# An axial-attention block on one core: the second branch's weight products move from the prologue into phases 0 to 2, and the tail gets a third input buffer

### What does this kernel compute?

```python
def _mha(x, qw, qb, kw, kb, vw, vb, pw, pb, rel):
    q = _conv1x1(qw, qb, x)...; k = _conv1x1(kw, kb, x)...; v = _conv1x1(vw, vb, x)...   # heads split
    att = jnp.einsum('bhndi,bhndj->bhnij', q, k) * HD ** (-0.5)
    att = jax.nn.softmax(att + bias[None, None], axis=-1)
    out = jnp.einsum('bhnij,bhndj->bhnid', att, v)
    return _conv1x1(pw, pb, out) + x

ax, ay = jnp.split(x, 2, axis=1)
ax = _mha(ax, ...); ay = _mha(ay.transpose(0, 1, 3, 2), ...).transpose(0, 1, 3, 2)
net = _conv1x1(cp_w, cp_b, jnp.concatenate([ax, ay], axis=1)) * ls1[None] + x
h = jax.nn.gelu(_conv1x1(m1_w, m1_b, net), approximate=False)
return _conv1x1(m2_w, m2_b, h) * ls2[None] + net
```

### Which lines change?

Ahead of the phases only branch y (the first one, `BR0`) has its weights multiplied; the first queries go to more banks, so that no query waits for a bank of its own step to be emptied. The products of branch x stand in phases 0 (query and key weights) and 1 and 2 (one head of the value and output weights per step), in the banks `ps_mlp` that the MLP uses later. The loads are put in that order, with semaphores of each branch. In the tail the tile `xt` serves as a third input buffer, and a block's input is loaded three blocks ahead in place of two.

```diff
@@ -110,8 +110,11 @@
 
         mo = sb("mo", [P, FT, BLK], F32R)
 
...
+
+        BR0 = attended(0)[0]
+        stage = [ay[:, at:at + 4 * NH * P].rearrange("p (w h c) -> p w h c", w=4, h=NH)
+                 for at in ((0, HW) if BR0 == 0 else (HW, 0))]
+        st_q, st_k, st_v, st_p = ([stage[b][:, w] for b in range(T)] for w in range(4))
         st_cp = ax[:, 0:T * DIM].rearrange("p (t o) -> p t o", t=T)
         st_m1 = ax[:, T * DIM:3 * T * DIM].rearrange("p (t o) -> p t o", t=T)
         st_m2 = hid[:, :, 0:DIM]
...
+
+        ps_first = [[*ps_un, ps_z[1], ps_z[2]], ps_z]
+        ps_ow = [*ps_mlp, *ps_o]
 
...
         gaps_zeroed = sem("gaps_zeroed")
         qk_in = [sem("qk_x_in"), sem("qk_y_in")]
-        vp_in = sem("vp_in")
-        rel_in = sem("rel_in")
...
         mlp_in = sem("mlp_in")
         pads_zeroed = sem("pads_zeroed")
         ident_made = sem("ident_made")
@@ -144,6 +149,7 @@
         o_prep = sem("o_prep")
         ohi_prep = sem("ohi_prep")
         olo_prep = sem("olo_prep")
...
         nethi_late, netlo_late = (w[:, :, :, :].rearrange("p a b c -> p (a b c)")[:, 0:T * BLK]
                                   .rearrange("p (t n) -> p t n", t=T) for w in (xt_hi, xt_lo))
-        x_tails = [x_tail, xs]
+        x_tails = [x_tail, xs, xt[:, :, :, :].rearrange("p a b c -> p (a b c)")[:, 0:T * BLK]
+                   .rearrange("p (t n) -> p t n", t=T)]
...
         def tail_arrived(eng, c):
 
             if isinstance(c, int) and c > FIRST:
-                if c % 2:
-                    eng.wait_ge(late_in, 16 * ((c - FIRST) // 2 + 1))
-                else:
-                    eng.wait_ge(tail_in, 16 * (FIRST + 1 + (c - FIRST) // 2))
-                return x_tails[c % 2]
+                turn, k = divmod(c - FIRST, 3)
+                eng.wait_ge((tail_in, late_in, last_in)[k], 16 * (turn + (FIRST + 1 if k == 0 else 1)))
+                return x_tails[k]
@@ -295,14 +301,14 @@
             load_weights(br0, (0, 1), qk_in[br0])
...
             load_columns(0, br0, 2 * pair0)
             load_columns(1, br0, 2 * pair0 + 1)
-            load_weights(1 - br0, (0, 1), qk_in[1 - br0])
             sp.wait_ge(gaps_zeroed, 1)
             load_rel(br0)
             sp.wait_ge(pads_zeroed, 2)
             load_rows(0, br0, 2 * pair0)
             load_rows(1, br0, 2 * pair0 + 1)
-            load_weights(br0, (2, 3), vp_in)
-            load_weights(1 - br0, (2, 3), vp_in)
+            load_weights(br0, (2, 3), vp_in[br0])
+            load_weights(1 - br0, (0, 1), qk_in[1 - br0])
+            load_weights(1 - br0, (2, 3), vp_in[1 - br0])
             load_rel(1 - br0)
...
                 if isinstance(q, int) and q == PHASES - 1:
                     sp.wait_ge(s_done, STEPS)
                     load_tail(FIRST + 1, xs, late_in)
+                    sp.wait_ge(xthi_made, STEPS)
+                    sp.wait_ge(xtlo_made, STEPS)
+                    load_tail(FIRST + 2, x_tails[2], last_in)
...
             for c in range(FIRST, BLOCKS):
-                if c + 2 < BLOCKS:
+                if c + 3 < BLOCKS:
                     sp.wait_ge(net_made, 2 * c + 2)
-                    load_tail(c + 2, x_tails[c % 2], (tail_in, late_in)[c % 2])
+                    k = (c - FIRST) % 3
+                    load_tail(c + 3, x_tails[k], (tail_in, late_in, last_in)[k])
                 sp.wait_ge(stored, 16 * c + 16)
                 store(c, nets[(c - FIRST + 1) % 2])
             sp.wait_ge(stored, 16 * (BLOCKS + 1))
@@ -369,32 +379,51 @@
                 mm(ps, w_hi, a_lo, start=False, stop=False)
                 return mm(ps, w_hi, a_hi, start=False, stop=last)
 
-            def query_weights(n, b):
+            def query_weights(n, b, bank):
                 pe.wait_ge(vectors_in, 16)
                 pe.wait_ge(qk_in[b], 32)
                 for h in range(NH):
-                    mm(ps_z[n][:, h * P:(h + 1) * P], st_q[:, b, h], st_k[:, b, h], start=True, stop=True)
+                    last = mm(bank[:, h * P:(h + 1) * P], st_q[b][:, h], st_k[b][:, h], start=True, stop=True)
+                last.then_inc(u_prep, 1)
                 for h in range(NH):
                     at = b * NH + h
-                    last = mm(ps_mlp[1][:, at:at + 1], st_k[:, b, h], cols[:, C_QB + at:C_QB + at + 1],
+                    last = mm(ps_mlp[1][:, at:at + 1], st_k[b][:, h], cols[:, C_QB + at:C_QB + at + 1],
                               start=True, stop=True)
                 last.then_inc(u_prep, 1)
 
-            def output_weights():
-                pe.wait_ge(vp_in, 64)
-                for b in range(T):
-                    for m in range(NH):
-                        last = mm(ps_mlp[0][:, b * NH:(b + 1) * NH], st_p[:, b, m],
-                                  cols[:, C_VB + b * NH:C_VB + (b + 1) * NH], start=(m == 0), stop=(m == NH - 1))
-                last.then_inc(o_prep, 1)
-                pe.wait_ge(uhi_prep, T)
-                pe.wait_ge(ulo_prep, 2 * T)
-                for n in range(T * NH):
-                    b, h = 1 - n // NH, n % NH
-                    if n >= 4:
-                        pe.wait_ge(olo_prep, n - 3)
-                    mm(ps_ow[n % 4][:, :], st_v[:, b, h], st_p[:, b].rearrange("p m o -> p (m o)"),
-                       start=True, stop=True).then_inc(o_prep, 1)
+            def output_weight(b, h, bank):
+                pe.wait_ge(vp_in[b], 32)
+                mm(bank[:, :], st_v[b][:, h], st_p[b].rearrange("p m o -> p (m o)"),
+                   start=True, stop=True).then_inc(o_prep, 1)
+
+            def output_bias(b, bank):
+                for m in range(NH):
+                    last = mm(bank[:, 0:NH], st_p[b][:, m], cols[:, C_VB + b * NH:C_VB + (b + 1) * NH],
+                              start=(m == 0), stop=(m == NH - 1))
+                last.then_inc(obias_done, 1)
+
+            def first_query(hs, br, h):
+                pe.wait_ge(xhi_made[hs], 1)
+                pe.wait_ge(xlo_made, hs + 1)
+                three(ps_first[hs][h][:, 0:BLK], u_hi[:, br, h], u_lo[:, br, h], x_hi[:, hs, :], x_lo[:, hs, :],
+                      True, True).then_inc(u_done, 1)
+
+            def second_branch(q, hs):
+
+                b = 1 - BR0
+                if q == 0 and hs == 0:
+                    pe.wait_ge(olo_prep, NH)
+                    query_weights(1, b, ps_mlp[0])
+                if q in (1, 2):
+                    n = 2 * (q - 1) + hs
+                    if n < 2:
+                        pe.wait_ge(ulo_prep, 2 * T)
+                    else:
+                        pe.wait_ge(olo_prep, NH + n - 1)
+                    output_weight(b, n, ps_mlp[n % 2])
+                    if n == NH - 1:
+                        pe.wait_ge(olo_prep, 2 * NH - 1)
+                        output_bias(b, ps_mlp[0])
@@ -535,6 +564,8 @@
                 if later is not None:
                     query(q + 1, 0, later[0], 2)
                     query(q + 1, 0, later[0], 3)
+                if isinstance(q, int) and q < 3:
+                    second_branch(q, 0)
                 if prev is not None:
                     project(s, 0, prev[0], 2, 1 - buf)
                 if c is not None and known(c):
@@ -555,8 +586,12 @@
                 if later is not None:
                     query(q + 1, 1, later[0], 2)
                     query(q + 1, 1, later[0], 3)
+                if isinstance(q, int) and q < 3:
+                    second_branch(q, 1)
                 if c is not None and known(c):
                     contract(c - 1, 1)
+                if isinstance(q, int) and q in (0, 3):
+                    pe.wait_ge(olo_prep, NH if q == 0 else 2 * NH)
                 project(s, 1, cur[0], 0, buf)
                 if later is not None:
                     probs_t(s + 1)
...
             br0 = attended(0)[0]
-            query_weights(0, br0)
+            query_weights(0, br0, ps_z[0])
             pe.wait_ge(uhi_prep, 1)
             pe.wait_ge(ulo_prep, 2)
-            for m in range(NH):
-                query(0, 0, br0, m)
-            query_weights(1, 1 - br0)
+            for h in range(NH):
+                first_query(0, br0, h)
             scores(0, 0)
-            output_weights()
-            for m in range(NH):
-                query(0, 1, br0, m)
+            for h in range(NH):
+                first_query(1, br0, h)
+            for h in range(NH):
+                if h >= 2:
+                    pe.wait_ge(u_out, NH + h - 1)
+                output_weight(br0, h, ps_ow[h])
+            pe.wait_ge(u_out, NH + 3)
+            output_bias(br0, ps_z[2])
             pe.wait_ge(ident_made, 2)
             pe.wait_ge(pads_zeroed, 2)
-            pe.wait_ge(olo_prep, T * NH)
+            pe.wait_ge(obias_prep, 1)
+            pe.wait_ge(u_out, 2 * NH)
             probs_t(0)
-            pe.wait_ge(obias_prep, T)
             for q in range(7):
+                if q == 2:
...
+                    pe.wait_ge(uhi_prep, T)
```

(136 more changed lines are left out.)

### Where does the old version spend its time?

One profiled execution on the slowest core, in us unless ns is written; L12 is line 12 of the kernel. 1 busy time (PEld: TensorE's weight loads), 2 busy tenths in 40 slices (PEclk: granted clock), 3 DMA queues, 4 the chain that ended last, 5 costly groups with the idle time before them and its releaser, 6 DMA issues.

```text
span 1843.6 us, 52238 instructions
## 1 busy us (share of the span) xinstructions
PE 1787.9 (97%) x18208; PEld 1646.4 (89%) x18208; DVE 1468.5 (80%) x2110; ACT 1222.3 (66%) x2396; POOL 733.5 (40%) x568
## 2 busy tenths in 40 slices
PE   7888999999999999999999999999999999999998
PEld 5777899999999999999999999999999999999887
DVE  5767787888888887878787888888887888788865
ACT  4656676767767676767676767767676767676731
POOL 1241434344434343444434344434343444434343
PEclk9999999999999999999999999999999999999999
DMA  4111111112121212121211111121212121212111
GB/s 133 41 37 32 60 53 58 59 52 65 55 65 51 68 45 75 45 75 45 69 50 59 60 51 65 55 65 54 65 45 75 45 75 45 74 45 67 41 61 50
DMA packets 54272, 107.23 MB, mean 58 GB/s; under 512 B 7632, under 2 KB 27088, under 8 KB 54224
## 3 DMA queue, kind: packets, MB, share of 16 engines
q1 hardware_dynamic: 54080, 106.56, 18.0%
q10 hardware_dynamic: 144, 0.02, 0.0%
HBM read 80.86 MB, written 25.69 MB: 58 GB/s over the span
## 4 chain that ended last, share of the span: by engine, by line
PE 90%; DVE 7%; issue 1%; DMA 1%; POOL 1%; ACT 0%; SPq 0%; DVEq 0%; ACTq 0%; POOLq 0%
PE ps_mlp L368 11%; PE ps_mlp L370 11%; PE ps_mlp L369 11%; PE ps_s L408 11%; PE ps_z L441 8%; PE ps_z L423 6%; PE ps_z L368 6%; PE ps_z L370 6%; PE ps_z L369 6%; PE ps_s L368 6%; PE ps_s L370 4%; PE ps_s L369 4%; DVE z_lo L882 1%; DVE prob L865 1%; DVE score L842 1%
## 5 line engine op out<-in xcount | busy, mean ns | idle before, releaser
L683 ACT ACTIVATE z_hi<-ps_z 128x448 fp32r<-128x448 f32 x448 | 207.4, 549 | 264.1 <-PE ps_z L441 261.4
L1055 POOL TENSOR_TENSOR x_lo<-xs,x_hi 128x448 fp32r<-128x448 f32 x112 | 189.6, 1693 | 398.4 <-DVE x_hi L836 398.4
L647 ACT ACTIVATE u<-ps_s,u_bias 128x448 f32<-128x448 f32 x448 | 273.3, 652 | 26.4 <-PE ps_s L370 26.3
L368 PE MATMUL ps_z<-z_hi,o_lo 128*128 128x224 f32 x896 | 256.1, 286 | 5.7 <-DVE z_lo L882 5.7
L882 DVE TENSOR_TENSOR z_lo<-ps_z,z_hi 128x448 fp32r<-128x448 f32 x448 | 247.6, 615 | 1.0 <-ACT z_hi L683 1.0
L369 PE MATMUL ps_z<-z_lo,o_hi 128*128 128x224 f32 x896 | 247.2, 276 | 0.0
L370 PE MATMUL ps_z<-z_hi,o_hi 128*128 128x224 f32 x896 | 246.5, 275 | 0.0
L842 DVE TENSOR_TENSOR score<-ps_s,rel 120x896 f32<-120x896 f32 x112 | 122.3, 1092 | 124.5 <-PE ps_s L408 124.4
L408 PEld LDWEIGHTS ps_s<-xs,u 128*56 128x56 f32 x7168 | 196.4, 133 | 22.7 <-issue 16.2
L1060 POOL TENSOR_TENSOR xt_lo<-xt,xt_hi 128x512 fp32r<-128x512 f32 x112 | 145.5, 1300 | 172.7 <-ACT xt_hi L659 172.7
L408 PE MATMUL ps_s<-xs,u 128*56 128x56 f32 x7168 | 211.0, 217 | 0.0
(11 more groups left out here) (139 smaller groups left out, 4769.4 us busy)
## 6 DMA issues: line engine op xcount, KB each, us to landing
xs<-xseq SPq DMA_DIRECT2D x112, 224.0 KB, 2.7
xt<-xtok SPq DMA_DIRECT2D x224, 112.0 KB
x_tail<-xtail SPq DMA_DIRECT2D x53, 448.0 KB, 3.4
out<-net SPq DMA_DIRECT2D x53, 448.0 KB, 2.5
xs<-xtail SPq DMA_DIRECT2D x3, 448.0 KB, 3.9
out<-u SPq DMA_DIRECT2D x3, 448.0 KB, 2.7
ay<-wq SPq DMA_DIRECT2D x2, 256.0 KB, 4.1
ay<-wk SPq DMA_DIRECT2D x2, 256.0 KB, 4.6
```

Of the source, the lines that this page charges most:

```text
L368: mm(ps, w_lo, a_hi, start=first, stop=False)
L647: nc.scalar.activation(u[:, :, h, :], ps_un[h % 2][:, 0:BLK].rearrange("p (s i) -> p s i", i=L), ACT.Identity, bias=u_bias[:, br, h:h + 1] ...
L683: nc.scalar.activation(weighed(z_hi, buf, 2 * hs + kk, sq), weighed_ps(kk, sq), ACT.Copy).then_inc(made, 1)
L1055: nc.gpsimd.tensor_tensor(x_lo[:, hs, :], xs[:, hs, :], x_hi[:, hs, :].bitcast(F32), ALU.subtract).then_inc(xlo_made, 1)
```

### What were the times without the change?

| | before |
|---|---|
| three runs, us | 1857.69, 1847.4, 1845.01 (median 1847.4) |
| profiled execution: time / span, us | 1845.38 / 1843.6 |
| granted TensorE clock, mean of the span | 0.993 |
| PE busy | 1787.9 us (97%) |
| PEld / DVE / ACT / POOL busy | 1646.4 / 1468.5 / 1222.3 / 733.5 us |

### Did it help?

The edit saved 0.99% of the run time.

| | before | after |
|---|---|---|
| runs, us (same chip) | 1845.01 to 1857.69, median 1847.47 of 6 | 1825.92 to 1834.37, median 1831.3 of 6 |
| profiled execution: time / span, us | 1845.38 / 1843.6 | 1832.34 / 1830.4 |
| granted TensorE clock, mean of the span | 0.993 | 0.995 |
| PE / DVE busy, us | 1787.9 / 1468.5 | 1783.8 / 1467.2 |

The ratio of after to before is 0.9901, 95% interval 0.9876 to 0.9926. The two profiled executions differ by 13.0 us, their spans by 13.2 us.

What follows compares the result with a forecast made beforehand. TensorE was taken as busy 97% of the span and as bounding the 50 phases between the ends, which don't change. The sum was 1847.4 - 5.5 + 1 - 2.5 = 1840.4, forecast as 1840 us, range 1833 to 1847.

Steps and rivals of the forecast that it cites:

- The prologue, forecast 5.5 us: Ahead of the phases: with fewer weight products there, phase 0 starts its first softmax about 5.5 us earlier.
- I had said 2.7 us: Before the first scores: TensorE's x products take 1.7 us, and the bias columns hold the first copy another 1 us.
- the 5.8 us forecast: Prologue, 22.85 to 28.66 us: VectorE makes eight output remainders before the softmax of step 0, 5.8 us.
- The four remainders and the bias: On VectorE before the softmax of step 1: four y remainders of 0.70 us and a bias still cost 3 us.
- Phases 0 to 2, charged with 1 us: Moved output products, query products and five VectorE remainders mostly hide in partly idle engines there; 1 us is charged.
- The rival I had named: VectorE waits in five visits for late products, 5 x 1.5 us, plus a 2.2 us clock fall: 1852 us; no separate chance.
- The clock, counted as nothing: TensorE's clock, 0.50 at 42 to 44 us after idling: query products fill that stretch, but no gain is counted.
- a possible new fall: Before the first transposes: TensorE may idle there instead, so nothing is counted for the clock.
- The tail, forecast 2.5 us: In the tail: the third buffer lets loads leave before the previous store ends, removing TensorE's four `hid_lo` waits, 2.5 us.

### Why was the prediction wrong: the right places, the clock left out and the tail priced too low?

The change made the kernel faster by 16.2 us (1847.47 to 1831.3 us). I had forecast a saving of 7 us, with 1840 us as the likeliest time and 1833 us as the low end. The main cause is the front, the weight products of branch x taken out of the prologue: with the old tail put back the change still saved 10.5 us of a median of 1848.03 us, of which 5.8 us are the shorter prologue and, by an estimate, about 3 us a higher clock. The third input buffer alone saved 6.2 us. Both parts act where I had said, but both were mis-sized: I had 4.5 us for the front and 2.5 us for the tail.

**The prologue, forecast 5.5 us: right, 5.8 us.** The softmax of step 1 started at 28.37 us in place of 34.13 us. The parts of this term were less exact than their sum, so its closeness is in part luck. The scores of step 0 came 1.7 us earlier (16.10 to 14.41), and I had said 2.7 us. I had put all 1.7 us of the moved query products on the path, but the copies of the queries on ScalarE would have held the scores back without them: those copies ended at 15.10 us before, only 1.0 us ahead of the scores. From the scores to the second half of the softmax 12.6 us became 6.3 us, a saving of 6.2 us against the 5.8 us forecast. The four remainders and the bias that still stand ahead of step 1's softmax gave back 2.2 us (5.47 us became 7.62 us), where I had charged 3 us. The softmax's place on VectorE alone saves nothing: when only it was put ahead of the eight remainders, with all of them kept, step 1's softmax started later than before, at 36.52 us. Which of the rest saved the time stays open. Half of the output products and remainders left the prologue, and on TensorE the queries of step 1 come ahead of the products that stayed and the transposes no longer wait for the remainders; no run parts them.

**Phases 0 to 2, charged with 1 us: nothing measured.** Four steps at full clock, after the change with three of the four moved output products in them, took 49.2 us, and 49.9 us before. With the front alone, whose trace has as much time at half clock as the one before (24.5 us), the kernel was 5.8 us ahead when the phases became bound by TensorE, as far as the changed kernel at step 1. So the charge of 1 us was wrong too. The products hid in the waits of TensorE, and the remainders of VectorE in the time in which TensorE transposes and makes scores. The rival I had named, VectorE waiting in each visit for a late product, did not occur.

**The clock, counted as nothing: a step that failed.** I had seen that it was at half at 42 to 44 us and that the moved products would fill the idle stretch ahead of it, and I let this cancel against a possible new fall. It is a term of its own. In the kernel before, the first 200 us held 24.5 us at half clock, in stretches where TensorE waits 1.3 to 3.1 us for the softmax in each step. When those waits were filled with matmuls that nobody reads, the clock stayed full up to 200 us, TensorE became the limit 9.2 us earlier, and the kernel was 6.8 us faster with more work. The change did part of this on its way: 17 us at half clock in its trace. At 0.38 us each (9.2 / 24.5) the 7.5 us less are worth about 3 us; in the traces the changed kernel's lead over the one before grew by 2.0 us, from 5.8 us at step 1 to 7.8 us. That pair of traces alone would be luck: with the same front and the old tail a trace held 24.5 us, and the kernel with only the third buffer, which runs the old front, 30.5 us. The runs show it: the mean clock was 0.9925 before, 0.9947 with the front alone and 0.9960 with the whole change, and none of the 12 runs that had the new front was below 0.993, against 17 of 39 runs with the old one and nothing filled in. The Trainium skill, TensorE: Matmul & The Clock Gate, section HAM oscillation — how this bites in real kernels, tells of a like pattern, with waits for DMA between bursts of matmuls that throttle the array again, and it puts the cost at half of the throttled time. An estimate by that section is 12.3 us for 24.5 us, more than the 9.2 us measured here. A likely reason, not tested, is that much of the chain here runs on VectorE while TensorE is slow.

It isn't shown which moved instruction keeps the clock up. In three of the four steps that now hold an output product TensorE's waits before its transposes became shorter, from 1.3 to 1.8 us to 0.8 to 0.9 us, and the changed kernel's trace has no fall until 98 us, when the products are over. Eight added matmuls at the place of the moved query products did take away the fall at 42 us in the trace of that run, but others followed, and the time was 0.9986 of before with an interval of 0.9969 to 1.0003.

**The tail, forecast 2.5 us: 5.2 us in the trace, 6.2 us timed alone.** The mechanism was right. Each load stood in the DMA queue behind the store of an earlier block; VectorE waited for the input before it turned to the hidden values, as the program has it, and these then came late to TensorE. With the third buffer the waits for inputs are gone. The failed step is the size. I had priced one line, TensorE's wait for `hid_lo`, 2.5 us. TensorE's idle time in the tail fell by 3.4 us, as its waits for `hid_lo` went from 2.5 to 0.2 us and those for `xt_lo`, which I had left out, from 1.8 to 0.8 us. Its busy time fell by another 1.8 us with the same 367 matmuls. Most of this may be the restart behind a wait, which no row of waits shows: the first matmul behind a wait took 0.45 us of the chain and one in a running train 0.21 us, and the waits went from nine to three, so an estimate is 6 x 0.24 = 1.4 us. 3.4 + 1.8 is the 5.2 us. Why the time alone gives 1 us more isn't shown. In one trace with the old tail (the kernel with matmuls added before its transposes) a wait for an input was followed by a fall of the clock in the tail, which took 87.0 us; neither trace with the new tail has one.

**The sum.** By the two traces it is 5.8 (prologue) + 2.0 (clock) + 0.2 (up to the last phase) + 5.2 (tail) = 13.2 us, the difference of the spans. Against the 7 us forecast that is 0.3 us from the prologue, 1 us that I charged for the phases, 2.0 us of clock, 2.7 us of tail and the 0.2 us. The medians differ by 3 us more, since the execution profiled of the kernel before was 2.1 us faster than its median (1845.38 against 1847.47 us) and that of the changed one 1.0 us slower (1832.34 against 1831.3 us). The clock accounts for part of this: it is 0.0035 higher over the runs, but only 0.002 higher in the traces. Of the front's 10.5 us, 5.8 us are shown as the shorter prologue, and its mean clock, higher by 0.0022, is worth about 3 us at 1.2 to 1.5 us for each 0.001; the last 1 to 2 us stay open. They are less than the interval of the 10.5 us, which reaches from 7.8 to 16.6 us.

### What carries over to other kernels?

Set-up work that one branch needs only later belongs in the first loop iterations, where a chain of short steps leaves the engines idle; here it cost nothing there, and the prologue became 5.8 us shorter. If a profile shows the granted clock at half in a stretch of such waits, price it as a term of its own, and try added matmuls that nobody reads in all of them: they show what the clock costs. Filling one stretch showed nothing in the time, and one trace of each kernel is not enough, as the falls differ from one execution to the next. When a wait of TensorE is to be removed, price every row of its waits and a restart for each of them, not one row: here the one row had 2.5 us, all rows fell by 3.3 us and the tail by 5.2 us.

### What did the runs show that I had not expected?

Kernels of nearly the same work differ in the clock by how TensorE's first 200 us are filled: 0.9925 over 27 runs before, 0.9976 over 10 runs with 55 matmuls added. The same instructions differ too from one execution to the next: the old front's first 200 us held 24.5 us at half clock in one trace and 30.5 us in another, and TensorE became the limit at 193.99 and at 197.55 us. In the one execution profiled with one stretch filled, falls came elsewhere: against the kernel before, the granted clock of 25 to 50 us rose from 0.86 to 1.00, and that of 75 to 100 us fell from 1.00 to 0.86.
